# Graph layer with a routed feed-forward block: segment sums of two edge quads at a time, another opening of the edge loop, and extra matmuls in TensorE's waits

**Profiler page.** One profiled execution on the slowest core, in us unless ns is written; L12 is line 12 of the kernel. 1 busy time (PEld: TensorE's weight loads), 2 busy tenths in 40 slices (PEclk: granted clock), 3 DMA queues, 4 the chain that ended last, 5 costly groups with the idle time before them and its releaser, 6 DMA issues.

```text
span 1251.3 us, 19368 instructions
## 1 busy us (share of the span) xinstructions
PE 1116.9 (89%) x5742; PEld 695.2 (56%) x5742; DVE 881.9 (70%) x2552; ACT 604.1 (48%) x1480; POOL 651.8 (52%) x592
## 2 busy tenths in 40 slices
PE   5999968988999998989898989898979559999996
PEld 3777744554555554545454545454545436666664
DVE  4877747787887888887878887878787504545444
ACT  2454326565665656565656565656565322222220
POOL 2434456576657567676757676767674102222222
PEclk9999978999999999999999999999998769999998
DMA  9674356776777767676767676767675312243420
GB/s 269 216 248 154 134 174 197 205 229 205 226 204 224 214 191 220 202 219 195 221 186 216 198 213 200 212 200 214 189 219 161 127 38 91 89 106 96 132 71 1
DMA packets 134538, 222.25 MB, mean 178 GB/s; under 512 B 33484, under 2 KB 87140, under 8 KB 134424
## 3 DMA queue, kind: packets, MB, share of 16 engines
q0 software_dynamic: 38960, 112.32, 30.9%
q1 hardware_dynamic: 95464, 108.61, 27.9%
HBM read 191.25 MB, written 33.69 MB: 180 GB/s over the span
## 4 chain that ended last, share of the span: by engine, by line
PE 48%; DVE 22%; issue 6%; ACT 5%; DMA 3%; DVEq 2%; POOL 1%; SPq 0%; POOLq 0%; ACTq 0%
PE bank L2120 9%; PE bank L2130 8%; DVE arena L1438 8%; PE bank L1188 7%; PE bank L731 7%; PE bank L1204 5%; DVE arena L1444 4%; PE bank L1187 3%; PE bank L1212 2%; PE bank L740 2%; DMA arena<-kv_table,f_idx 2%; ACT f_dkv L1338 2%; DVEq L1428 1%; POOL arena L1150 1%; PE bank L1196 1%
## 5 line engine op out<-in xcount | busy, mean ns | idle before, releaser
L1150 POOL DMA_INDIRECT arena<-kv_table,f_idx x416 | 499.9, 1202 | 254.6 <-issue 112.0
L1338 ACT ACTIVATE f_dkv<-bank 128x512 f32<-128x512 f32 x416 | 224.7, 593 | 113.2 <-PE bank L1188 113.0
L1438 DVE TENSOR_TENSOR arena<-arena,f_dkv 128x2048 f32<-128x2048 f32 x104 | 237.3, 2282 | 19.1 <-DMA arena<-kv_table,f_idx 17.9
L1188 PE MATMUL bank<-w_side,f_attr 64*128 64x512 f32 x832 | 217.4, 598 | 0.0
L1204 PE MATMUL bank<-arena,f_give 128*64 128x256 f32 x832 | 117.5, 403 | 46.6 <-DVE f_agg_turned L1432 45.3
L1444 DVE CUSTOM_DVE_ANT_0 arena<-bank,arena 128x256 f32<-128x256 f32 x416 | 151.6, 421 | 3.6
L2050 POOL DMA_INDIRECT out_rows<-x_ans,x_target x32 | 49.9, 1561 | 194.0 <-DVEq L2086 194.0
L2130 PE MATMUL bank<-arena,x_mid 128*128 128x256 f32 (+2 forms) x528 | 113.0, 373 | 0.0
L1330 ACT ACTIVATE f_give<-f_give,f_gate 128x64 f32<-128x64 f32 x416 | 110.0, 346 | 0.2 <-DVE f_gate L1424 0.2
L2120 PE MATMUL bank<-x_cols,arena 128*128 128x489 f32 x256 | 108.5, 583 | 0.7 <-ACT x_cols L2093 0.7
L1204 PEld LDWEIGHTS bank<-arena,f_give 128*64 128x64 f32 x832 | 57.3, 140 | 87.9 <-issue 73.4
(11 more groups left out here) (231 smaller groups left out, 1732.4 us busy)
## 6 DMA issues: line engine op xcount, KB each, us to landing
f_row<-in_dst_row SPq DMA_DIRECT2D x52, 504.0 KB
arena<-in_e_w SPq DMA_DIRECT2D x16, 1024.0 KB, 5.3
f_attr<-in_attr_pair SPq DMA_DIRECT2D x52, 256.0 KB
arena<-kv_table,f_idx POOLq DMA_INDIRECT x416
f_window<-parts_table SPq DMA_DIRECT2D x104, 63.0 KB
kv_table<-n_kv SPq DMA_DIRECT2D x25, 256.0 KB, 2.0
parts_table<-n_parts SPq DMA_DIRECT2D x25, 192.0 KB, 1.9
slots<-n_zeros SPq DMA_DIRECT2D x16, 258.0 KB, 3.6
```

The lines of the kernel that those rows point to most:

```text
L1150: g.indirect_dma_start(kv[:, (place % RING) * QUAD + j, :], None, kv_table, bass.IndirectOffsetOnAxis(ap=idx[:, (place // 2) % RING, (plac ...
L1188: nc.tensor.matmul(out_, attr[part, (n // 2) % 2, at:at + P], w[part, :], start=False, stop=True).then_inc(proj_done, 1)
L1338: a.activation(dkv[:, (n % 2) * QUAD + j, :], banks[PROJ_BANKS[j]][:, :], ACT.Silu).then_inc(silu_done, 1)
L1438: d.tensor_tensor(here, here, dkv[:, (n % 2) * QUAD:(n % 2 + 1) * QUAD, :], ALU.mult).then_inc(mul_done, 1)
```

**Timings so far.**

| | before |
|---|---|
| median of 3 runs | 1255.97 us (1251.51 to 1258.99) |
| profiled execution | 1253.07 us, span 1251.3 us |
| TensorE (PE) busy | 1116.9 us, 89% |
| VectorE (DVE) busy | 881.9 us, 70% |
| ScalarE (ACT) busy | 604.1 us, 48% |
| GpSimd (POOL) busy | 651.8 us, 52% |
| mean granted TensorE clock | 0.966 |
| node stage / edge loop / experts | about 0 to 165 / 165 to 1003 / 1003 to 1251 us |

**Computes.**

```python
q_i, k_j, v_j = q[dst], k[src], v[src]
dk = silu(edge_attr @ Wdk.T + bdk); dv = silu(edge_attr @ Wdv.T + bdv)
attn = silu(sum(q_i * k_j * dk, axis=1)) * cosine_cutoff(edge_weight)
msg = v_j * dv * attn[:, None]
agg = segment_sum(msg, dst, num_segments=3125)
x = x + (xn + agg @ Wo.T + bo) + mix(xn)
x = x + experts(layernorm(x))       # top 1 of 8 experts, capacity 489
```

**Modification.** Sums are made for two quads in one go, in every odd slot, into the two halves of bank 4's partitions. One copy and two transposes then serve both quads, and the turned result lies where the sums lay. VectorE adds both halves one slot later. The ring of gathered rows has 5 quads and `give` 3; a gather waits for the pair that holds its predecessor. The target rows are copied once, in the node stage, to an int16 table, and the loop loads `row` from there as int16. At the loop's beginning ScalarE zeroes `agg_turned` instead of GpSimd, and the first slots come ahead of, or between, the preparations. TensorE runs 16, 12 and 36 further matmuls of bfloat16 constants into bank 3, which nobody reads, between the steps that follow the loop. The SBUF of `wm`, `kv_blocks` and `blocks` is shared with `h`, and some side steps have moved by a slot.

```diff
@@ class Windows
+    def store(self, sp, signal):
+        sp.wait_ge(self.own, 6)
+        sp.dma_start(self.v["short_rows"], self.short[0:GROUPS, :]).then_inc(signal, 16)
...
@@ def build_near_edges
-    RING = 4
+    RING, GIVES, IDS = 5, 3, 4
...
-        row = b("row", [P, 2, UC * P], i32)
+        row = b("row", [P, 2, UC * P], i16)
...
+        def summed(i):
+            if i == QUADS_ALL:
+                return (LAST,)
+            return tuple(q for q in (i - 2, i - 1) if real(q)) if i % 2 and 0 < i < QUADS_ALL else ()
+        def sums_until(q):
+            return (q + 1) // 2 + 1
         def rounds(slot, before, after, prepare, opening):
-            prepare()
             for i in range(-before, -1):
                 slot(i, 0, i)
+            prepare()
+            slot(-1, 0, -1)
             opening()
-            for i in range(-1, NR * RQ + after):
+            for i in range(NR * RQ + after):
...
@@ gpsimd
                 if i >= 0:
-                    g.wait_ge(sum_done, i + 1)
+                    g.wait_ge(sum_done, sums_until(i))
...
-                g.memset(agg[:, :, :], 0.0).then_inc(zero_made, 1)
...
@@ tensor
+            def sums(i):
+                quads = summed(i)
+                t.wait_ge(give_ready, quads[-1] + 1)
+                ready(t, agg_done, quads[0])
                 for j in range(QUAD):
-                    half = slice((j % 2) * SIDE, (j % 2 + 1) * SIDE)
-                    last = nc.tensor.matmul(banks[4][half, 0:D], give[:, k % 2, j, :], kv[:, (k % RING) * QUAD + j, D:2 * D],
-                                            start=(j < 2), stop=(j >= 2))
+                    for half, q in enumerate(quads):
+                        last = nc.tensor.matmul(banks[4][half * SIDE:(half + 1) * SIDE, 0:D], give[:, q % GIVES, j, :], kv(q)[:, j, D:2 * D],
+                                                start=(j == 0), stop=(j == QUAD - 1))
                 last.then_inc(sum_done, 1)
+            def turn(i):
+                n = len(summed(i)) * SIDE
+                t.wait_ge(total_ready, i // 2 + 1)
                 for k in range(KB):
-                    last = nc.tensor.matmul(banks[4][:, D + k * SIDE:D + (k + 1) * SIDE], total[:, k * P:(k + 1) * P], stack[:, :],
-                                            start=True, stop=True)
+                    last = nc.tensor.transpose(banks[4][:, k * P:k * P + n], total[0:n, k * P:(k + 1) * P], v["ident"][0:n, 0:n])
                 last.then_inc(turn_done, 1)
...
+                def run_on(count, bank):
+                    for _ in range(count):
+                        nc.tensor.matmul(bank[:, :], b_ones[:, :], b_parts[:, :], start=True, stop=True)
...
                 pairs.wo_matmul(t, n + 1, banks[6])
+                run_on(16, banks[3])
...
+                run_on(12, banks[3])
                 route.places(t, NR - 3, banks[2])
+                run_on(36, banks[3])
@@ scalar
+                    for k in range(KB):
+                        a.activation(agg[:, k, :], pairs.eps[:, 0:1].to_broadcast([P, ROWS]), ACT.Copy, scale=0.0).then_inc(zero_made, 1)
                     pairs.w.heads_scalar(a, banks[5])
...
@@ vector
+            def gathered(i):
+                turned = banks[4][:, 0:D].rearrange("p (k h n) -> p k h n", k=KB, h=2)
+                firsts = [d.value_load(base_i[0:1, bass.ds(q, 1)], min_val=0, max_val=ROWS - P) for q in summed(i)]
+                d.wait_ge(turn_done, i // 2 + 1)
+                for half, q in enumerate(summed(i)):
+                    ready(d, agg_done, q)
+                    here = agg[:, :, bass.ds(firsts[half], SIDE)]
+                    d.tensor_tensor(here, here, turned[:, :, half, :], ALU.add).then_inc(agg_done, 1)
...
+                if summed(i - 1):
+                    gathered(i - 1)
                 if real(i + 3):
                     picks(i + 3, r, k + 3)
...
-                if real(i - 1):
-                    gathered(i - 1)
```

More of the change, by code:

```diff
@@ L105, in spans @@
         own.link(d.tensor_tensor(span[:, :], span[:, :], low[:, :], ALU.subtract))
+        own.link(d.tensor_copy(self.short[0:GROUPS, :], rows[0:GROUPS, :]))
         own.link(d.tensor_scalar(self.need[:, :], self.need[:, :], low[:, 0:1], float(P), ALU.is_gt, ALU.mult))
@@ L116, in take @@
         v, widest = self.v, self.widest
-        own = Own(d, self.own, 7)
+        own = Own(d, self.own, 8)
         d.wait_ge(self.spread_done, 1)
@@ L274, in _ @@
                     mix.load_layer(sp)
+                if c == 5:
+                    windows.store(sp, x_out)
                 if c == 6:
@@ L283, in _ @@
                 sp.wait_ge(rows_out[h], 48 * ((NT + 1 - h) // 2))
-            sp.wait_ge(x_out, 16 * (NT + 4))
+            sp.wait_ge(x_out, 16 * (NT + 5))
             sp.wait_ge(zero_out, 16 * (EXPERTS * CT // 2))
@@ L575, in b @@
         def b(name, shape, dt=fp32): return sb("w_" + name, shape, dt)
-        self.heads, self.blocks = b("heads", [P, HB]), b("blocks", [P, P])
-        self.k_blocks, self.kv_blocks = b("k_blocks", [P, 2, KB, P]), b("kv_blocks", [P, KB, P])
-        self.wm, self.m = b("wm", [P, KB, D]), b("m", [P, KB, D])
+        self.heads = b("heads", [P, HB])
+        self.k_blocks, self.m, self.shared = b("k_blocks", [P, 2, KB, P]), b("m", [P, KB, D]), b("shared", [P, 2 * KB, 2 * P])
+        self.wm, self.kv_blocks = self.shared[:, 0:KB, :], self.shared[:, KB, :].rearrange("p (k c) -> p k c", k=KB)
+        self.blocks = self.shared[:, KB + 1, 0:P]
         self.w1, self.w2 = b("w1", [P, 2 * KB, 2 * D]), b("w2", [P, 2 * KB, D])
@@ L1102, in load @@
                   .then_inc(half_in[side], 16)
-                sp.dma_start(row[0:KW, side, :], v["dst_row"][one_, at * P:(at + UC) * P].to_broadcast([KW, UC * P]))\
+                sp.dma_start(row[0:KW, side, :], v["short_rows"][2 * u:2 * u + 2, :].rearrange("g e -> (g e)").unsqueeze(0).to_broadcast([KW, UC * P]))\
                   .then_inc(half_in[side], 16)
@@ L1120, in slot @@
                     n = (k + 5) // 2
-                    load(r * (RQ // 2) + n, n % 2, n % RING)
+                    load(r * (RQ // 2) + n, n % 2, n % IDS)
                 if k == 2 and r >= 2:
@@ L1132, in _ @@
                 pairs.fetch(sp, 0)
-                sp.dma_start(stack[:, :], v["stack"]).then_inc(once, 16)
                 rounds(slot, 2, 0, lambda: None, lambda: None)
                 for e in range(2):
-                    sp.wait_ge(sum_done, QUADS_ALL - 3 + 2 * e)
+                    sp.wait_ge(sum_done, sums_until(QUADS_ALL - 4 + 2 * e))
                     experts.load_first(sp, e)
-                    sp.wait_ge(sum_done, QUADS_ALL - 2 + 2 * e)
+                    sp.wait_ge(sum_done, sums_until(QUADS_ALL - 3 + 2 * e))
                     experts.load_second(sp, e)
@@ L1147, in _, with gathers @@
         def _(g):
-            def gathers(q, side, place):
+            def gathers(q):
                 for j in range(QUAD):
-                    g.indirect_dma_start(kv[:, (place % RING) * QUAD + j, :], None, kv_table,
-                                         bass.IndirectOffsetOnAxis(ap=idx[:, (place // 2) % RING, (place % 2) * QUAD + j:(place % 2) * QUAD + j + 1],
-                                                                   axis=0)).then_inc(rows_in[place % RING], 16)
+                    at = (q % 2) * QUAD + j
+                    g.indirect_dma_start(kv(q)[:, j, :], None, kv_table,
+                                         bass.IndirectOffsetOnAxis(ap=idx[:, (q // 2) % IDS, at:at + 1], axis=0)).then_inc(rows_in[q % RING], 16)
             def slot(i, r, k):
@@ L1158, in slot @@
                     return
-                n = k + RING
+                n = i + RING
                 if n % 2 == 0:
-                    g.wait_ge(half_in[(n // 2) % 2], r * (48 * RQ // 4) + 48 * (n // 4 + 1))
+                    g.wait_ge(half_in[(n // 2) % 2], 48 * (n // 4 + 1))
                     g.sem_inc(tick, 1)
                 if i >= 0:
-                    g.wait_ge(sum_done, i + 1)
+                    g.wait_ge(sum_done, sums_until(i))
                     g.sem_inc(tick, 1)
-                gathers(i + RING, (n // 2) % 2, n)
+                gathers(n)
             with g.If(g.value_load(v["near_flag"][0:1, 0:1], min_val=0, max_val=1)):
-                g.memset(agg[:, :, :], 0.0).then_inc(zero_made, 1)
                 g.iota(count[:, :], [[1, SIDE]], base=0, channel_multiplier=0,
-                       allow_small_or_imprecise_dtypes=True).then_inc(once, 16)
+                       allow_small_or_imprecise_dtypes=True).then_inc(once, 1)
                 rounds(slot, RING, 0, lambda: None, lambda: None)
@@ L1267, in slot @@
             def slot(i, r, k):
-                if real(i - 1):
-                    sums(i - 1, k - 1)
+                if k == 7 and r + 1 == NR:
+                    t.wait_ge(pairs.logit_done, r - 1)
+                if summed(i):
+                    sums(i)
                 if real(i + 2):
```

(45 more changed lines are left out.)

27 lines of the change are left out of this document (11 added, 16 removed).

**After the run.** The edit saved 0.72% of the run time.

| | before | with the change |
|---|---|---|
| median | 1255.39 us (1251.51 to 1259.29, 8 runs) | 1244.8 us (1243.48 to 1248.59, 8 runs) |
| ratio, 95% interval | 1 | 0.9928 [0.991, 0.9945] |
| profiled execution, span | 1253.07 us, 1251.3 us | 1245.17 us, 1243.4 us |
| TensorE / VectorE busy | 1116.9 / 881.9 us | 1095.2 / 867.8 us |
| mean granted TensorE clock | 0.966 | 0.967 |

The kernel became 0.7% faster. The predicted 1199 us, with a range of 1170 to 1230, was too low: of the 57 us forecast, about 10.6 came.

A forecast was written before the change was run, and what follows sets the result against it. The loop, about two thirds of the span, was taken as bound in each slot by the slower of TensorE and VectorE. Loop 52, beginning 4 and extra matmuls 1 us off: 1256 - 52 - 4 - 1 = 1199 us, range 1170 to 1230.

The forecast's parts named there:

- per slot both engines thus become some 0.5 us lighter: In the loop over the quads: TensorE and VectorE each lose some 0.5 us per slot, so the loop gets 52 us shorter.
- a cheaper turn: TensorE in the loop: two transposes serve two quads, saving 0.94 us a pair, 49 us over 52 pairs.
- a pick that reads half the bytes: VectorE in the loop: if the 0.48 us pick halves, that is 25 us over 104 quads.
- The two waits: In the loop: most of TensorE's 46.6 us behind additions and VectorE's 40.2 us behind turned sums go, without adding up.
- The beginning: Loop's opening: zeroing moved from GpSimd to ScalarE, first scores ahead of the opening; 4 us saved.
- The extra matmuls: Between loop and experts: they may keep the clock up for the experts' first transposes, 1.97 us for eight; 1 us saved.
- The strongest way to the other side: In the loop: eight gathers released at once land late, VectorE loses about 1.5 us net per pair; about 1275 us; slower: 0.06.

**Why the prediction was wrong.**

**The main cause.** The summing of two quads at a time fell into the wrong slots. The loop goes in slots, one per quad and eight to a round, here measured from the start of one of VectorE's products to the next. The slots of a round hold different side work, and each lasts as long as the engine that is full in it. With sums in every odd slot, slots 3 to 5, in which TensorE was never idle in the profiled round, hold four quads' sums instead of three: they took 23.96 us after against 23.21 before (mean of eight rounds), although the turn itself got cheaper; one pair at a low clock, told below, is what made them longer than before. With the pair moved by one slot they hold two quads' sums and took 22.20 us. Both additions with their two register loads fell into even slots, in some of which VectorE is nearly full (idle for 0.22 of 5.70 us in slot 0). Moving the pair by one slot, together with a few small steps that share its bank, gave 1201.08 us instead of 1244.8 with the same sums and additions, 43.7 us of the roughly 46 that were missing from the forecast. In the profiled executions 32.0 us of it lie in the loop (last product at 915.87 instead of 947.84 us) and 10.8 us between the loop and the experts. The loop was then 49.8 us shorter than before the change, so nearly all that had been forecast for it was there to be had, in the other slots. The small steps that moved with the pair, and the bound on the quads' first nodes that was taken one quad further, were not separated from it. One of the steps, TensorE's part in placing the tokens, took 0.37 us in slot 5 and left it. The steps are not the gain by themselves: with quad-by-quad sums and TensorE's two steps in the same slots as with the pair moved, the kernel took 1252.52 us.

**The step that failed: "per slot both engines thus become some 0.5 us lighter", so the loop 52 us shorter.** The prediction took 49 us off TensorE for a cheaper turn and 25 us off VectorE for a pick that reads half the bytes, called both engines 0.5 us lighter in each slot, and let the loop shrink by that. It failed in its use of an average. TensorE did lose work: the turn's records were busy for 68.8 us before and 23.1 after, 45.7 of the 49, and its whole busy time fell by 21.7 us although the extra matmuls, 3.40 + 5.17 + 7.71 = 16.3 us, were added, so 38 us in all, 0.37 us per quad. But a saving counts only in a slot which that engine fills. The mean slot fell from 7.77 to 7.62 us, 0.15 us, where 0.5 was forecast; TensorE's idle time per slot, worked out from its timeline, rose from 0.73 to 0.92 us. The loop's last product came 17.9 us earlier, not 52. For VectorE the size was off as well. Its 25 us are 0.24 us per quad and not 0.5, and the pick of query rows, forecast to halve from 0.48 us, took 0.35, 13.3 us in all (49.9 before, 36.6 after). VectorE's busy time per slot fell from 6.36 to 6.24 us.

The Trainium skill, page Perfetto Trace Analysis, section Optimization Strategy, says that where the most contended engine changes over time, interleaving the regimes may help beside optimizing within each. This case's trace agrees, on the scale of single slots: TensorE is busy for 4.16 of 7.09 us in one slot, where VectorE is busy for 6.10, and for 8.13 of 8.13 in the next, and a shift of the pair by one slot brought 43.7 us.

**The two waits went, and that was not the gain.** The sums' wait for the addition fell from 42.5 to 7.8 us, and VectorE's wait for the turned sums vanished, as forecast. But engines that hold each other in step wait somewhere: VectorE's product now waited 52.8 us for silu (0.8 before), the query 33.7 us for the scores (8.1). In the kernel with the pair moved by one slot the first wait was back at 38.7 us and the product's wait for silu still 49.9 us (40.3 + 9.6), and it was 43.7 us faster. Here a wait's size under its name said where the engines met, not what its removal was worth.

**A cost that nobody counted: the clock.** In the slot before slot 3 TensorE was busy for 4.16 of 7.09 us, the granted clock was 0.91 there and 0.87 in the slot after, and the sums of the pair at the head of slot 3 took 3.31 us instead of 1.95, at a granted clock of 0.57. On the mean of eight rounds this pair took 3.22 us; the 1.27 us beyond 1.95 are more than the 0.75 us by which slots 3 to 5 grew, so without them these slots would have become shorter. TensorE was idle for 2.93 us in the slot before on the mean of these rounds, 1.59 before the change and 1.47 with the pair moved by one slot. Ten of the loop's pairs were as slow, 14.4 us in all beyond 1.95 each; with the pair moved by one slot three were, 5.0 us. So some 9 us of the 32.0 us that the move brought in the loop are the clock's, if they count in full, which no run separates. The sums' mean was 426 ns (403 before, 394 with the pair moved by one slot). The Trainium skill, page TensorE: Matmul & The Clock Gate, Part 1, says that the array runs at 1.2 GHz after idling and at 2.4 GHz when it has been busy; this case's trace agrees: the ratio of 3.31 to 1.95, 1.7, and the granted 0.57 are those of a stretch mostly at the lower level.

**Additions in the even slots.** With additions of one column at a fixed place and no register loads, the kernel took 1225.64 us; the loop's last product came 15.7 us earlier, the even slots took 6.52 instead of 7.32 us, the odd ones 8.32 instead of 7.92, and slots 3 to 5 took 24.46, no less than with the additions. So the additions cost about 16 us of the loop where they stood, and slots 3 to 5 are TensorE's: when the pair moved, they shrank from 23.96 to 22.20 us, 1.76 us of the 3.15 us by which the whole round of eight slots shrank.

**The beginning: forecast 4 us, got none.** The head blocks did fall from 5.36 to 0.74 us once GpSimd no longer zeroed beside them, and the first product came at 178.00 instead of 184.87 us. But the zeroing, now 5.84 us on ScalarE, stands ahead of its copy of `w_m`, for which TensorE waited 5.97 us; the second product came at 194.23 us against 190.25 before, 4.0 us later. This is read from the timelines alone. With quad-by-quad sums put back and every other part of the change kept, the kernel took 1252.52 us, ratio 0.9996 [0.9979, 1.0014] to before: the ring of 5, the int16 rows, the opening and the extra matmuls are worth nothing together. In that kernel, too, the second product came 4.1 us late, and the rest of the loop made up 5.5 us.

**The tail: not in the sum, and it gave back 11.0 us.** From the last product to the experts it took 58.34 us after and 47.35 before. The last round ends in a pair and then a single quad, each going through sums, copy, turn and addition in the one bank while TensorE has little else: it waited 3.56 and 3.51 us for additions, the single quad's eight sums took 2.94 us at a granted clock of 0.62, where the first single quad's took 1.94 at 1.00, and the matmuls with `wo` 3.50 at 0.56, where 1.99 is usual. With 52 full pairs it took 47.53 us. With the last gate matmuls put behind the pair it took 55.11 us, and without the extra matmuls 55.28, so each of these is at most a part.

**The extra matmuls: forecast 1 us, got none.** The 36 ended at 999.8 us (992.08 + 7.71), TensorE then idled for 6.39 us, and the experts' first eight transposes took 1.97 us at a granted clock of 0.50, as before and as in the kernel without any extra matmuls (1242.81 us; the interval of its ratio overlaps the change's).

**The strongest way to the other side, gathers that land late, did not occur here.** VectorE's wait for gathered rows fell from 17.9 us to 7.9 in the four buffers and 2.1 in the fifth. It is a real danger all the same: with the sums behind both projections that wait was 84.2 us in the four buffers and the kernel took 1269.91 us.

**What to carry to other kernels.**

In a loop whose slots hold different side work, lay a change against each slot and the engine that is full in it; an average per slot told here of 52 us where 18 came. When work is bunched into every other slot, the parity is a choice: try both before anything else, and look at what the last, odd piece does in the tail. Ask of a wait where the engines would meet next, before its length is counted as a gain.

**What the runs showed of the hardware.**

- Sums into the two halves of a bank's partitions run side by side. Eight records into one half took 1.94 us (the loop's first single quad after the change), eight into the two halves in turn 1.08 (one quad before the change), and 16 into both halves 1.95. So quad by quad the sums already overlapped, and the pair gained 2 x 1.08 - 1.95 = 0.21 us on them. The first two in the timelines after and before:

```profile
198.34 1.94 PE L1224 MATMUL bank<-arena,f_give 128*64 128x256 f32 x8
...
604.57 1.08 PE L1204 MATMUL bank<-arena,f_give 128*64 128x256 f32 x8 [1.06 <-DVE f_agg_turned L1432]
```

- Four small VectorE operations took 5.36 us while GpSimd zeroed a tile of 128x6656 and 0.74 us without that.
- In front of an addition VectorE loads a register with the quad's base. With two such loads in a row it had no work for 1.29 us in one slot of the profiled round, and the profile names nothing that it waited for; with one load, before the change, such a gap was 0.64 us (ahead of the addition at 644.92 us). From 190 to 950 us these gaps came to 27.7 us before and 11.3 after.
- The pick read int16 instead of int32 and its mean went from 0.48 to 0.35 us for 126x512, not to half; in the kernel without additions its mean was 0.41 us.
